# Feed-forward pieces of one period of a two-layer decoder kernel, put at other half steps

**Profile.** One profiled execution on the slowest core, in us unless ns is written; L12 is line 12 of the kernel. 1 busy time (PEld: TensorE's weight loads), 2 busy tenths in 40 slices (PEclk: granted clock), 3 DMA queues, 4 the chain that ended last, 5 costly groups with the idle time before them and its releaser, 6 DMA issues.

```text
span 696.5 us, 10229 instructions
## 1 busy us (share of the span) xinstructions
PE 668.2 (96%) x3631; PEld 332.2 (48%) x3631; DVE 547.8 (79%) x1204; ACT 416.8 (60%) x538; POOL 161.1 (23%) x244
## 2 busy tenths in 40 slices
PE   8999999999999999999999999999999999999867
PEld 4434433555545455455554555544444444444345
DVE  6888887878889778887888887888597859995284
ACT  1367677764455734557345564367877586767755
POOL 3343334530012220122101221024220311121032
PEclk9999999999999999999999999999999999999999
DMA  6894879324130340304403052031622061200001
GB/s 205 231 306 174 239 238 276 107 52 136 44 76 1 95 124 13 77 1 121 108 1 77 22 130 79 22 102 73 156 63 63 31 153 46 64 3 18 1 10 52
DMA packets 39907, 65.97 MB, mean 95 GB/s; under 512 B 5616, under 2 KB 14320, under 8 KB 39856
## 3 DMA queue, kind: packets, MB, share of 16 engines
q1 hardware_dynamic: 38352, 64.13, 33.8%
q10 hardware_dynamic: 1504, 1.18, 0.6%
HBM read 37.51 MB, written 26.48 MB: 92 GB/s over the span
## 4 chain that ended last, share of the span: by engine, by line
PE 78%; DVE 9%; ACT 8%; issue 3%; POOL 1%; DMA 1%; DVEq 0%; ACTq 0%; POOLq 0%
PE psO L932 15%; PE psS L894 14%; PE psX L824 8%; PE psT L918 8%; PE psX L996 6%; PE psX L997 4%; PE psX L998 4%; PE psX L971 4%; PE psX L844 4%; ACT pt L1184 4%; DVE mx L1436 3%; PE psX L951 2%; PE psX L1051 2%; DVE am L1613 1%; PE psX L1043 1%
## 5 line engine op out<-in xcount | busy, mean ns | idle before, releaser
L1184 ACT ACTIVATE pt<-psT 128x1024 f32<-128x1024 f32 x250 | 255.6, 1022 | 194.6 <-PE psT L918 193.0
L1436 DVE TENSOR_REDUCE mx<-psS 128x1 f32<-128x512 f32 x512 | 325.2, 680 | 45.4 <-PE psS L894 45.3
L894 PE MATMUL psS<-ks,qs 48*128 48x512 f32 x512 | 141.4, 497 | 2.2 <-DVE mx L1436 2.1
L932 PE MATMUL psO<-pt,vg 128*32 128x512 f32 x1024 | 136.4, 605 | 0.3 <-ACT pt L1184 0.3
L894 PEld LDWEIGHTS psS<-ks,qs 48*128 48x128 f32 x512 | 56.0, 183 | 120.4 <-issue 63.9
L918 PE MATMUL psT<-qs,ks 50*128 50x512 f32 x500 | 110.3, 409 | 2.1 <-ACT pt L1184 1.5
L1583 DVE SCALAR_TENSOR_TENSOR xs<-psX,coef,xs 128x256 f32<-128x256 f32 x128 | 61.8, 483 | 28.6 <-PE psX L998 24.9
L692 POOL TENSOR_SCALAR lnw<-mv 128x4 f32<-128x4 f32 x14 | 3.2, 227 | 258.5 <-DVE mv L1318 258.5
L673 POOL TENSOR_TENSOR parts<-qf,parts 128x512 fp32r<-128x512 f32 x30 | 38.3, 1278 | 96.5 <-ACT parts L1126 96.4
L996 PE MATMUL psX<-moeh,xh 128*128 128x512 f32 x128 | 58.1, 454 | 0.0
L918 PEld LDWEIGHTS psT<-qs,ks 50*128 50x128 f32 x500 | 50.2, 185 | 14.0 <-ACT pt L1184 9.4
(11 more groups left out here) (151 smaller groups left out, 771.9 us busy)
## 6 DMA issues: line engine op xcount, KB each, us to landing
ks<-kd SPq DMA_DIRECT2D x62, 192.0 KB, 3.7
qs<-qd SPq DMA_DIRECT2D x62, 192.0 KB, 4.6
kd<-parts SPq DMA_DIRECT2D x15, 512.0 KB, 3.3
qd<-parts SPq DMA_DIRECT2D x15, 512.0 KB, 2.9
kd<-parts SPq DMA_DIRECT2D x16, 256.0 KB, 3.5
qd<-parts SPq DMA_DIRECT2D x16, 256.0 KB, 3.5
ctxb<-in_ctxT SPq DMA_DIRECT2D x7, 512.0 KB, 5.6
hh<-in_w SPq DMA_DIRECT2D x2, 1024.0 KB, 6.5
```

Of the source, the lines that this page charges most:

```text
L894: mm(psS[:, i % 3, :], qs[at:at + KR, 2 * g + a, k * P:(k + 1) * P], ks[at:at + KR, 2 * g + a, :], start=True, stop=True).then_inc(pe_s, 1)
L932: i = mm(psO[32 * j:32 * j + 32, :], vg[:, p % 2, k, g * GH + j, :], pt[:, s % RING, j, :], start=k == 0, stop=k == NT - 1, tile_position= ...
L1184: a(pt[:, G % RING, 2 * half:2 * half + 2, :], t_home(n("T")), ACT.Exp, scale=SCALE).then_inc(a_exp, 1)
L1436: v.tensor_reduce(mx[:, w // GH % 2, r, col:col + 1], psS[:, i % 3, :], AX.X, ALU.max).then_inc(v_max, 1)
```

**Timings so far.**

| what | value |
|---|---|
| median of 3 runs | 700.66 us (699.12 to 700.92) |
| the profiled execution: time, span | 698.31 us, 696.5 us |
| busy share: PE, DVE, ACT, POOL | 96%, 79%, 60%, 23% |
| busy tenths of DVE in the slice 505.0 to 522.4 us | 9 |
| granted TensorE clock, every slice | 9 (90% or more) |
| chain that ended last: PE, DVE, ACT | 78%, 9%, 8% |

**Reference program.**

```python
def _quant_act(x):
    scale = 127.0 / jnp.clip(jnp.max(jnp.abs(x), axis=-1, keepdims=True), EPS, None)
    return jnp.clip(jnp.round(x * scale), -128.0, 127.0) / scale
def _bitlinear(x, w):
    return jnp.einsum('bsi,oi->bso', _quant_act(x), _quant_weight(w))
def _L1_ffn_ref(x, w1, w2):          # 256 -> 1024 -> 256
    h = jax.nn.gelu(_bitlinear(x, w1), approximate=False)
    return _bitlinear(h, w2)

x = x + jnp.tanh(g_xattn[0]) * _L0_xattn_ref(_layernorm(x), ctx_1024, ctx_1024, ...)
x = x + jnp.tanh(g_ffn[0]) * _L0_ffn_ref(_layernorm(x), ...)     # top 2 of 8 experts
x = x + jnp.tanh(g_xattn[1]) * _L1_xattn_ref(_layernorm(x), ctx_1024, ctx_1024, ...)
x = x + jnp.tanh(g_ffn[1]) * _L1_ffn_ref(_layernorm(x), w1, w2)
```

**Modification.** Period 5 (`NP - 3`) gets a table of its own, SOON, in the form of the one that period 6 (`NP - 2`) has, LATE: per token tile the half steps of HQ, the two HT, and F2 with XOUT. Before, they lay at 17, 19, 20, 21 (XOUT 22) for the first tile and three half steps later for each further one. Half steps 32, 34, 35, 46 and 50 are 0, 2, 3, 14 and 18 of period 6. The two FILLs of period 6 (two matmuls at half step 14, three at 18) go away.

```diff
+SOON = ((17, 20, 22, 24), (23, 26, 28, 30), (29, 32, 32, 34), (35, 46, 46, 50))
 LATE = ((17, 20, 22, 24), (23, 28, 30, 32), (29, 42, 44, 46), (35, 46, 48, 52))
...
-            for t, (hq, h0, h1, f) in enumerate(LATE if p == NP - 2 else ()):
+            for t, (hq, h0, h1, f) in enumerate(LATE if p == NP - 2 else SOON if p == NP - 3 else ()):
                 put(p, hq, ("HQ", (t,)))
                 put(p, h0, ("HT", (t, 0)))
                 put(p, h1, ("HT", (t, 1)))
                 put(p, f, ("F2", (b, t)), ("XOUT", (b, t)))
-            for t in range(NT if p < NP - 2 else 0):
-                put(p, 17 + 3 * t, ("HQ", (t,)))
-                put(p, 19 + 3 * t, ("HT", (t, 0)))
-                put(p, 20 + 3 * t, ("HT", (t, 1)))
-                put(p, 21 + 3 * t, ("F2", (b, t)))
-                put(p, 22 + 3 * t, ("XOUT", (b, t)))
...
-        for s in (13,) if p <= B else (18,) if p == B + 1 else (14, 18) if p == B + 2 else (15, 18):
+        for s in (13,) if p <= B else (18,) if p == B + 1 else () if p == B + 2 else (15, 18):
             put(p, s, ("FILL", (3 if s == 18 else 2, 1)))
```

**After the run.** About level: a run takes 0.42% less time than it did.

The changed kernel takes 697.4 us (median; 696.65 to 698.5) against 700.2 us of the kernel before, measured again beside it (699.12 to 700.99). The ratio is 0.9958, 95% interval 0.9945 to 0.9971: 2.8 us or 0.42% faster.

What follows compares the result with a forecast made beforehand. The prediction took TensorE and VectorE to share the limit late in period 5, VectorE pacing after the change. Its terms, -3.0 + 0.4 + 0.8 + 0.5 = -1.3 us, became -1.8 us with a hiding wait: 698.9 us, range 696.0 to 701.2.

Steps and rivals of the forecast that it cites:

- TensorE and VectorE share the limit there: From half step 19 of period 5 on, both engines limit; VectorE is nine tenths busy.
- The credit for period 5: Half steps 20 to 31: TensorE loses 4.4 us, VectorE 2.8 us; VectorE then sets the pace, so about 3 us won.
- The charge for half steps 32 and 34: Period 6 start: 0.4 us for two transpose groups mostly filling a wait, about 0.8 us for the product in 34.
- the quantisation moved to half step 35: Period 6: small remaining charge, without a figure, since it meets a less busy VectorE.
- Half steps 46 and 50: Half steps 14 and 18 of period 6: 2.2 us of work replaces five fillers, 1.4 us; cost near 0.5 us.
- The way to a slower end: Period 5 backlog hardly shrinks (1 us won), moved work less fillers paid fully in period 6: 702.7 us; slower 0.11.
- The charges in period 6: Costs of the work moved into period 6: 0.4, 0.8 and 0.5 us.
- The further 0.5 us that a wait was to hide: The wait before period 6's first layer may hide some more, taking the sum of -1.3 us to -1.8 us.

**Why the prediction was right, and where it missed.**

The main cause: in half steps 18 to 31 of period 5, from which the change takes 4.28 us, VectorE set the pace and was also kept waiting by TensorE, and the change relieves both. VectorE's busy time fell from 27.14 to 24.49 us, because one quantisation and two evictions left the stretch; its idle time fell from 2.55 to 0.92 us, because TensorE's transposes and products moved from odd half steps, where PV already fills the time, to even ones, where TensorE otherwise waits for maxima and exponentials. In the kernel before VectorE waited 0.83 and 1.05 us for scores that stood behind PV and a transpose group; in the changed kernel one wait for scores is left, of 0.44 us. Each half is needed. With the quantisations put back to every third half step and all else as changed, the ratio to the kernel before was 0.9995 (0.9980 to 1.0009). With the pieces of three tiles one half step later, at odd ones, and all else as changed, it was 1.0026 (1.0014 to 1.0037). The change itself has 0.9958. Less TensorE work in the stretch does not win by itself: both runs had the changed kernel's 161 matmuls there, against 194 before.

Point by point:

- That TensorE and VectorE share the limit there was right: VectorE was 91% busy over half steps 18 to 31, and both the run with denser quantisations and the run with odd half steps lost the win.
- The credit for period 5 was the term that was mis-sized: 3 us for half steps 20 to 31, from VectorE's relief of 2.8 us. Measured there: 3.70 us, of which VectorE's busy time gave 2.07 us (22.39 to 20.32) and its idle time 1.63 us (2.45 to 0.82). The prediction took the idle time as fixed, though it named the odd half steps as the fuller ones. Its count was off by one as well: of the four transpose groups that it took out of these half steps only three lay there; the fourth left half step 19, which gave another 0.58 us.
- The charge for half steps 32 and 34, 0.4 + 0.8 = 1.2 us, came out at 0.89 us by half step 36.
- That the quantisation moved to half step 35 would cost little was wrong by 0.45 us: the score pair of half step 37 waited behind it, 0.95 us instead of 0.50.
- Half steps 46 and 50 were charged 0.5 us as the difference between the new work and the fillers' time. The size was near (0.39 us over half steps 46 to 52), the reasoning not: the fillers' 1.4 us were not a cost to be saved. Without them and with nothing else changed the ratio was 1.0011 (0.9997 to 1.0025), and in the profiled execution half steps 46 to 52 took 24.06 us instead of 21.03, as the granted clock fell to 0.50; the one run of that kernel with a mean granted clock of 1.000 took 698.5 us, where the kernel before took 698.28 to 699.47 us at that clock. The moved pieces are nearly free there because they take the fillers' place while VectorE is busy; with both in place half steps 46 to 52 took 0.96 us more than in the changed kernel, and the ratio was 0.9980 instead of 0.9958.
- The way to a slower end that the prediction named was that VectorE's backlog hardly shrinks. That is what the denser quantisations bring about: the win fell from 2.8 us to about 0.4 us by the ratio of 0.9995, yet not to a loss.

In sum the trace has -4.28 + 0.89 + 0.45 + 0.39 = -2.55 us, where the prediction's terms gave -1.3 us, and the runs have -2.8 us. The charges in period 6 came to 1.73 us, as forecast in all (1.7 us), though one of them was missing and another too high, which is luck. The further 0.5 us that a wait was to hide, which took the forecast to -1.8 us, did not show. The measured 697.4 us lie in the range of 696.0 to 701.2 us, below the forecast 698.9 us, mostly by the idle time in period 5.

What stays open: how the loss with the denser quantisations divides at full clock. In the profiled execution the granted clock fell to 0.50 behind one wait; of the 3.16 us lost in half steps 18 to 31, 2.10 us was VectorE's busy time and 1.06 us its idle time, to which the lower clock may have added. One run of that kernel had a mean granted clock of 1.000 and took 698.16 us, so the win is lost without the fall too, but no trace shows where.

**What to carry to other kernels.**

When two in-order engines feed each other step by step, take a stretch's time apart into the pacing engine's busy time and its idle time: moving work out lowers the first, moving the partner's work to the steps where it waits lowers the second, and moving one tile out gave only the first (1.65 us of the 4.28 us). Before counting filler work as a saving, see what the engine does behind it: useful work can take its place for almost nothing (0.39 us here for two transpose groups and a product), and an empty place can cost more than the filler (3.03 us in the profiled execution, in which the clock fell).

**What the runs showed of the hardware.**

Short waits stood ahead of falls of TensorE's granted clock. With only the fillers gone, two waits of 0.20 and 1.04 us (the second for a maximum, until 561.03 us) came before it fell from 1.00 to 0.50, that is from 2.4 to 1.2 GHz; PV then took 1.93 us instead of 1.07 at the same place of the kernel before, and eight transposes 1.86 us instead of 1.09. With the quantisations denser, a wait of 0.67 us came before a fall to 0.50. The Trainium skill's page "TensorE: Matmul & The Clock Gate" (section "A second HAM failure mode: psum-queue depth-cycling") tells of a kernel whose frequent small idles between groups of matmuls made the clock swing between its two levels; the trace without the fillers agrees, with falls to 0.50 behind the waits of both places.

The fall isn't certain. With only the fillers gone, one run of ten had a mean granted clock of 1.000 over its span, the others 0.990 to 0.998. With the quantisations denser, a wait of 0.86 us at 522.07 us had none behind it. In the tail of the kernel the 4 us around a wait of 2.97 us had a granted clock of 0.78 in the changed kernel's profiled execution, and the second-layer product behind the wait took 1.86 us; the same place of the kernel before, with a wait of 2.98 us, had 1.00 and 1.03 us. From that product to the end of the span it was 20.95 us against 19.97.
